# A fixed order of steps for each engine in a cross-attention and feed-forward kernel on eight cores, and eight of twenty copies of transposed probabilities moved to ScalarE

## The chip, the cores and the metric

The kernel runs as one program on the 8 cores of one Trainium2 chip. Each core has a matrix engine (TensorE, PE in the profile), a vector engine (VectorE, DVE), an activation engine (ScalarE, ACT), a general engine (GpSimd, POOL) and a queue engine that issues DMAs (SyncE, SP). There is no traffic between cores: each takes 512 of the 4096 rows. The metric is the device time of the slowest core, in microseconds (us); lower is better.

## The reference

Four layers, each added to `x` (2 x 2048 rows of 512), each on a layer-normed input:

```python
x = x + L0_xattn(layernorm(x), ctx, Wq, Wkv, Wo)      # 16 heads of 32, keys from 154 context rows of 256
x = x + L0_ffn(layernorm(x), W_fc, W_proj)            # y = relu(x W_fc^T)^2 W_proj^T (2048 hidden), then 5 spiking steps on y
x = x + L1_xattn(layernorm(x), ctx, Wq, bq, Wk, bk, Wv, bv)   # one head of 512, softmax(q k^T) v
x = x + (layernorm(x) @ CB^T) * (SCB / 127) + bias
```

The spiking steps are a scan of five threshold updates of `mem = 0.9 mem + y - reset`; their spike count, divided by 5, is the layer's result.

## The kernel before

Each core holds its 512 rows as T = 4 tiles of 128 (index `t`). Nearly every product is done in three passes: an operand is split into a rounded part `hi` and a rest `lo`, and `split_matmul` (lines 91 to 95) adds hi x hi, hi x lo and lo x hi into one PSUM bank. So every matrix product needs an ACT step that makes `hi` (a copy with rounding), then a DVE or POOL step that makes `lo` (a subtraction). The weights come in 44 pieces of 128 x 512 in the order of the list `WEIGHTS`: SP loads piece j into a ring of seven raw buffers, ACT makes `hi` (`weight_hi`), POOL makes `lo` (`weight_lo`), and only then does SP reload that raw buffer.

The stages:

- Start: layer norm "a" of four tiles (DVE statistics, POOL inverse deviation, DVE apply), PE transposes, the first keys and queries.
- First attention: 16 steps `s` = (group `g` of four heads, row tile `t`). For each step PE makes the scores, DVE the row maxima, ACT four exponentials, DVE the reciprocals, POOL the normalisation. When four steps of a group are through, PE transposes the probabilities in NB = 5 blocks, which lie in one of two PSUM banks in turn; DVE copies each block out (`probs_copy`, line 710; 20 copies in all), and PE multiplies them with the values (`values`). Between these come the query products of the next group (`q_part`, four parts each) and the output product of a group (`output_product`).
- Folding and the second norm "b": the second attention's query and key weights are multiplied together (`folded`), the new rows are normed and transposed, and the first two hidden blocks are made in halves.
- Feed-forward: 16 hidden blocks of 128 (`hidden(f)`, 12 matmuls of 512 columns each) and their projections (`project(f, t)`, 3 matmuls each, accumulating in the bank of row tile t). The projections of blocks 0 to 7 follow the hidden blocks one for one; those of blocks 8 to 15 are held until the last hidden block is made.
- Tail: the last held projections, the spiking steps (`neurons`, ten DVE instructions a tile), norm "c", the second attention, norm "d" and the last linear layer, tile by tile in a pipeline of all engines, and the stores.

What sets the order: every engine runs its own instruction stream in program order and waits on semaphores. Up to the end of the feed-forward the order of each stream comes from loops over `s` and `f` with fixed places for the other steps (constants `PT_AT`, `PV_AT`, `WEIGHTS_AT`, `Q_PARTS`). In the tail each engine has a written list (`TAIL_PE`, `TAIL_ACT`, `TAIL_DVE`, `TAIL_POOL`). `TAIL_PE` holds four `keep_busy` entries, 4 + 2 + 4 + 4 = 14 matmuls of ones by ones whose result nobody reads (line 1201). At the start `warm` makes 12 + 2 + 2 such matmuls (line 902).

## Time and profile before

| what | value |
|---|---|
| runs shown, median (lowest to highest) | 219.88 us (219.64 to 220.22) |
| the profiled execution, its own time | 219.22 us |
| its slowest core's span, first to last instruction | 217.7 us |
| around the span (219.22 - 217.7) | 1.5 us |
| spans of the eight cores | 215.5 to 217.7 us |
| PE, DVE, ACT, POOL busy on the slowest core | 92%, 61%, 41%, 51% |

Times in the rows are microseconds from the first instruction of core 1, unless ns is said. A row of the timeline merges neighbouring instructions of one kind: `x8` means eight. The duration of a PE row includes the way through the array, so consecutive matmuls overlap: how fast PE really goes is read from the difference between two start times. "idle before" in square brackets tells how long the engine stood and which instruction released it. PEclk is the granted clock of TensorE, 1.00 being 2.4 GHz and 0.50 being 1.2 GHz.

### The profile page before, as it was taken

To read this page: it belongs to the slowest core of one execution; us is meant where nothing else is said; L and a number is where in the kernel's file an instruction comes from. 1 tells how busy PE (TensorE), PEld (TensorE's weight loads), DVE (VectorE), ACT (ScalarE), POOL (GpSimd) and SP (SyncE) were. 2 spreads that over 40 slices of the span, in tenths; PEclk is the share of its full clock that TensorE was granted. 3 is DMA by queue.
4 is the path that set the end of the run, shared out by engine and by line. 5 is a ranking of instruction groups with operands and counts; after the bars stand their busy time and mean duration, and the time that the engine had idled before them with its cause. 6 is when DMAs were issued, how large, how long until landed. Compare 5 with 4: busy or idle time off the path is not lost.

```text
span 217.7 us, 3864 instructions; the slowest of 8 cores (215.5 to 217.7 us)
## 1 busy us (share of the span) xinstructions
PE 201.0 (92%) x1084; PEld 156.4 (72%) x1084; DVE 132.7 (61%) x252; ACT 90.1 (41%) x252; POOL 111.0 (51%) x133
## 2 busy tenths in 40 slices
PE   7579996997999997999999999999999999999785
PEld 7467564373838756888888888887788888887564
DVE  3693567367874249827754553337657787978752
ACT  2346788667543011655754544454460012222210
POOL 2543559945456003489876774449956111114450
PEclk9999999699999999999999999999999999999999
DMA  6997013308501100036575655530000000000022
GB/s 132 263 317 190 2 48 98 99 0 217 218 3 40 58 0 3 0 88 155 178 160 148 148 145 125 164 98 2 3 0 0 0 3 0 2 2 3 0 96 96
DMA packets 11172, 17.97 MB, mean 83 GB/s; under 512 B 1296, under 2 KB 4240, under 8 KB 11024
## 3 DMA queue, kind: packets, MB, share of 16 engines
q1 hardware_dynamic: 11152, 17.73, 30.0%
q8 instruction: 9, 0.15, 0.3%
q14 instruction: 11, 0.09, 0.1%
HBM read 16.68 MB, written 1.05 MB: 81 GB/s over the span
## 4 chain that ended last, share of the span: by engine, by line
PE 75%; DVE 9%; issue 6%; ACT 3%; POOL 3%; DMA 3%; SPq 0%; DVEq 0%; POOLq 0%; ACTq 0%
PE psum_rows L93 10%; PE psum_rows L94 10%; PE psum_rows L95 10%; PE psum_q L93 6%; PE psum_q L95 5%; PE psum_q L94 5%; PE psum_o L93 4%; PE psum_o L95 3%; PE psum_o L94 3%; PE psum_rows L981 3%; DMA x_rows<-x 3%; ACT exps L527 2%; PE psum_tr L992 2%; PE psum_o L1002 2%; DVE stats L620 2%
## 5 line engine op out<-in xcount | busy, mean ns | idle before, releaser
L379 POOL TENSOR_SCALAR var_eps<-mean_var 128x1 f32<-128x1 f32 x16 | 3.9, 246 | 49.6 <-DVE mean_var L625 49.6
L527 ACT ACTIVATE exps<-psum_rows,minus_max 128x154 f32<-128x154 f32 x64 | 24.1, 393 | 12.1 <-DVE minus_max L702 11.2
L373 POOL TENSOR_TENSOR fc_lo<-raw,fc_hi 128x512 fp32r<-128x512 f32 x16 | 21.8, 1372 | 10.2 <-ACT fc_hi L480 10.1
L417 POOL TENSOR_TENSOR probs<-exps,inv_sum 128x512 f32<-128x512 f32 x16 | 16.6, 1040 | 17.9 <-DVE inv_sum L745 17.9
L93 PE MATMUL psum_rows<-pr_hi,h_hi 128*128 128x512 f32 x64 | 25.2, 394 | 0.0
L94 PE MATMUL psum_rows<-pr_lo,h_hi 128*128 128x512 f32 x64 | 25.0, 391 | 0.0
L95 PE MATMUL psum_rows<-pr_hi,h_lo 128*128 128x512 f32 x64 | 24.9, 390 | 0.0
L373 POOL TENSOR_TENSOR pr_lo<-raw,pr_hi 128x512 fp32r<-128x512 f32 x16 | 21.5, 1348 | 6.5 <-ACT pr_hi L480 6.5
L646 DVE TENSOR_TENSOR h_lo<-hidden_rows,h_hi 128x512 fp32r<-128x512 f32 x16 | 15.0, 936 | 14.1 <-ACT h_hi L583 14.1
L702 DVE TENSOR_REDUCE minus_max<-psum_rows 128x4 f32<-128x616 f32 x16 | 12.7, 797 | 10.1 <-PE psum_rows L981 9.7
L710 DVE COPY pt<-psum_tr 128x512 f32<-128x512 f32 (+1 forms) x20 | 13.0, 683 | 6.9 <-PE psum_tr L992 6.9
L832 DVE SCALAR_TENSOR_TENSOR x_rows<-psum_rows,x_rows 128x256 f32<-128x256 f32 x40 | 14.1, 417 | 3.5 <-PE psum_rows L95 3.3
L594 ACT CAST xt_hi<-psum_tr 128x512 fp32r<-128x512 f32 x8 | 4.7, 586 | 26.3 <-PE psum_tr L1150 26.3
L583 ACT CAST h_hi<-hidden_rows 128x512 fp32r<-128x512 f32 x16 | 9.9, 621 | 12.1 <-DVE hidden_rows L814 12.1
L95 PEld LDWEIGHTS psum_rows<-pr_hi,h_lo 128*128 128x128 f32 x64 | 12.0, 188 | 2.6
L93 PEld LDWEIGHTS psum_rows<-pr_hi,h_hi 128*128 128x128 f32 x64 | 12.0, 188 | 2.6
L93 PE MATMUL psum_o<-xt_hi,fc_hi 128*128 128x512 f32 (+1 forms) x36 | 13.5, 375 | 0.4 <-DVE hidden_rows L814 0.4
L94 PEld LDWEIGHTS psum_rows<-pr_lo,h_hi 128*128 128x128 f32 x64 | 12.0, 188 | 2.5
L93 PE MATMUL psum_q<-xt_hi,fc_hi 128*128 128x512 f32 (+1 forms) x36 | 13.4, 372 | 0.2 <-DVE hidden_rows L814 0.2
L814 DVE SCALAR_TENSOR_TENSOR hidden_rows<-psum_o,hidden_rows 128x512 f32<-128x512 f32 x8 | 5.5, 688 | 12.9 <-ACT hidden_rows L577 12.9
L94 PE MATMUL psum_q<-xt_lo,fc_hi 128*128 128x512 f32 (+1 forms) x36 | 13.3, 370 | 0.0
L95 PE MATMUL psum_o<-xt_hi,fc_lo 128*128 128x512 f32 (+1 forms) x36 | 13.3, 370 | 0.0
(184 smaller groups left out, 525.0 us busy)
## 6 DMA issues: line engine op xcount, KB each, us to landing
raw<-weights SPq DMA_DIRECT2D x44, 256.0 KB, 2.9
x_rows<-x SPq DMA_DIRECT2D x4, 256.0 KB, 4.2
wv_sb<-wv SPq DMA_DIRECT2D x2, 512.0 KB, 8.0
wq_sb<-wq SPq DMA_DIRECT2D x1, 1024.0 KB, 9.5
out<-x_rows SPq DMA_DIRECT2D x3, 256.0 KB, 2.1
wk_sb<-wk SPq DMA_DIRECT2D x1, 512.0 KB, 5.4
wk_sb<-wk SPq DMA_DIRECT2D x1, 384.0 KB, 7.8
bv_rows<-bv SPq DMA_DIRECT2D x1, 256.0 KB, 6.6
```

The costliest lines, as they stand in the source:

```text
L93: nc.tensor.matmul(out, stat[0], mov[0], start=start, stop=False)
L94: nc.tensor.matmul(out, stat[0], mov[1], start=False, stop=False)
L95: return nc.tensor.matmul(out, stat[1], mov[0], start=False, stop=stop)
L373: nc.gpsimd.tensor_tensor(lo, raw[:, j % RAW_RING], hi.bitcast(F32), ALU.subtract).then_inc(w_lo_done, 1)
L417: nc.gpsimd.tensor_tensor(first, tile[:, :, 0:P], scale.to_broadcast([P, GH, P]), ALU.mult)
L527: ins = nc.scalar.activation(exps[:, s % 2, h * CTX:(h + 1) * CTX], score_slot(s)[:, h // 2, (h % 2) * CTX:(h % 2 + 1) * CTX], ACT.Exp, bi ...
L583: nc.scalar.copy(h_hi[:, f % HELD], hidden_rows[:, f % 3]).then_inc(h_hi_done, 1)
L646: nc.vector.tensor_tensor(to, source, hi.bitcast(F32), ALU.subtract).then_inc(done, 1)
L702: nc.vector.tensor_reduce(minus_max[:, s], score_slot(s).rearrange("p a (h c) -> p a h c", h=2), AX_X, ALU.max, negate=True).then_inc(max_ ...
L710: nc.vector.tensor_copy(pt[0:SIZE[b], (NB * g + b) % PT_RING], bank(turn)[0:SIZE[b]]).then_inc(tr_done, 1)
L832: nc.vector.scalar_tensor_tensor(out=x_rows[:, t, cols], in0=psum_rows[:, t, cols], scalar=thresholds[n], in1=x_rows[:, t, cols], op0=ALU. ...
L981: mm = nc.tensor.matmul(score_slot(s)[:, two], q[half, g % 2, rows], k[half, g].rearrange("p a n -> p (a n)"), start=(step == 0), stop=(st ...
```

## The change

All loops and tail lists are replaced by four lists that hold every step of the whole kernel, `ORDER_PE`, `ORDER_ACT`, `ORDER_DVE`, `ORDER_POOL`. SP's stream is not touched, and neither is the amount of work, but for the following. The 14 `keep_busy` matmuls of the tail are gone (the 16 `warm` matmuls of the start stay, in the same portions). Blocks 1 and 3 of each group's five transposed probability blocks are copied by ACT, eight copies in all, the other twelve stay on DVE; for that a semaphore `pt_by_act` is added, and who waits for a block's copy asks `evicted(turn)`. Steps are cut finer, so that they can lie apart: `hidden(f, k)` and `project(f, t)` are single steps of three matmuls, `output_product(t, g)` too, `keys` and `keys1` come piece by piece, `neurons(t, n)` one threshold at a time, statistics and moments apart. The lists are far too long to print; the stretches that the prediction speaks of:

```diff
-TAIL_PE = [("project", 0, 0, 8), ("project", 1, 0, 8), ("project", 2, 0, 6), ("turn_c", 0), ("project", 3, 0, 1),
-           ("project", 2, 6, 8), ("project", 3, 1, 3), ("scores", 0), ("project", 3, 3, 5), ("turn_c", 1),
-           ("project", 3, 5, 8), ("turn_p", 0), ("scores", 1), ("keep_busy", 4), ("turn_c", 2), ("values", 0), ("keep_busy", 2), ("turn_p", 1),
-           ("keep_busy", 4), ("scores", 2), ("keep_busy", 4), ("turn_c", 3), ("values", 1), ("turn_p", 2), ("scores", 3), ("turn_d", 0), ("values", 2),
...
+COPIED_BY_ACT = (("p", 0, 1), ("p", 0, 3), ("p", 1, 1), ("p", 1, 3), ("p", 2, 1), ("p", 2, 3), ("p", 3, 1), ("p", 3, 3))
+ORDER_PE = [("warm", 12), ("turn", "a", 0), ("warm", 2), ("turn", "a", 1), ("warm", 2), ("keys", 0), ("turn", "a", 2),
+    ("turn", "a", 3), ("first", 0, (0, 1)), ("first", 0, (2,)), ("keys", 1, 0), ("first", 1, (0, 1, 2)), ("scores", 0),
+    ("scores", 1), ("q", 1, 0), ("q", 1, 1), ("q", 1, 2), ("keys", 1, 1), ("keys", 1, 2), ("scores", 2), ("q", 1, 3),
+    ("scores", 3), ("values_first",), ("values_rests",), ("q", 2, 0), ("scores", 4), ("q", 2, 1), ("q", 2, 2),
+    ("scores", 5), ("q", 2, 3), ("scores", 6), ("turn_probs", 0, 0), ("turn_probs", 0, 1), ("scores", 7), ("q", 3, 0),
+    ("q", 3, 1), ("turn_probs", 0, 2), ("scores", 8), ("turn_probs", 0, 3), ("q", 3, 2), ("scores", 9), ("q", 3, 3),
...
+    ("hidden", 11, 1), ("hidden", 10, 3), ("project", 8, 0), ("hidden", 11, 2), ("hidden", 11, 3), ("hidden", 12, 0),
+    ("hidden", 12, 1), ("hidden", 12, 2), ("hidden", 12, 3), ("hidden", 13, 0), ("hidden", 13, 1), ("hidden", 13, 2),
+    ("hidden", 13, 3), ("project", 9, 2), ("hidden", 14, 0), ("hidden", 14, 1), ("hidden", 14, 2), ("hidden", 14, 3),
+    ("project", 9, 0), ("project", 8, 1), ("hidden", 15, 0), ("hidden", 15, 1), ("hidden", 15, 2), ("hidden", 15, 3),
...
+    ("project", 14, 3), ("project", 15, 3), ("turn_c", 1), ("scores1", 0), ("turn_c", 2), ("turn_p", 0), ("scores1", 1),
+    ("values", 0), ("turn_p", 1), ("scores1", 2), ("turn_c", 3), ("values", 1), ("turn_p", 2), ("scores1", 3),
+    ("values", 2), ("turn_p", 3), ("turn_d", 0), ("values", 3), ("turn_d", 1), ("linear", 0), ("turn_d", 2),
+    ("linear", 1), ("turn_d", 3), ("linear", 2), ("linear", 3), ("linear", 3, 1)]
+ORDER_ACT = [("table",), ("rows_hi", "a", 0), ("rows_hi", "a", 1), ("w_hi", 0), ("w_hi", 1), ("keys_hi", 0, 0),
+    ("rows_hi", "a", 2), ("rows_hi", "a", 3), ("w_hi", 2), ("keys_hi", 0, 1), ("first_q_hi", 0), ("w_hi", 3),
+    ("w_hi", 4), ("w_hi", 5), ("first_q_hi", 1), ("w_hi", 6), ("exp", 0), ("exp", 1), ("keys_hi", 1, 0), ("q_hi", 1),
...
+ORDER_DVE = [("stats", "a", 0), ("moments", "a", 0), ("stats", "a", 1), ("moments", "a", 1), ("stats", "a", 2),
+    ("stats", "a", 3), ("apply", "a", 0), ("moments", "a", 2), ("apply", "a", 1), ("moments", "a", 3),
...
+        def probs_copy(g, b):
+            turn = ("p", g, b)
+            if g >= 2:
+                act.wait_ge(pv_done, g - 1)
+            act.wait_ge(tr_filled, TURNS.index(turn) + 1)
+            nc.scalar.copy(pt[0:SIZE[b], (NB * g + b) % PT_RING], bank(turn)[0:SIZE[b]]).then_inc(pt_by_act, 1)
...
+        def hidden(f, k, half=None):
+            cols = slice(k * P, (k + 1) * P)
+            rows = slice(0, ROWS) if half is None else slice(half * HALF, (half + 1) * HALF)
+            if k == 0:
+                if f >= 2:
+                    pe.wait_ge(sq_done, f - 1)
```

In `ORDER_ACT` the piece `("w_hi", j)` waits for the landing of weight piece j. Before, ACT made pieces 0 and 1 ahead of the first exponentials, and 2 to 7 one by one between the exponentials of steps 2 to 8. In `ORDER_POOL` all normalisations come one after the other, with pieces 0 to 5 of `w_lo` ahead of them, piece 6 behind the first and pieces 7 to 11 behind the last.

## Rows read from the trace of the kernel before

**Rows 1.** The page, busy time by engine.
```profile
PE 201.0 (92%) x1084; PEld 156.4 (72%) x1084; DVE 132.7 (61%) x252; ACT 90.1 (41%) x252; POOL 111.0 (51%) x133
```
**Rows 2.** The cores' spans and mean granted TensorE clock.
```profile
core 1: 217.7 us, clock 0.992
core 2: 215.5 us, clock 1.000
```
**Rows 3.** Chain of work that ended last, pieces: start, duration, what.
```profile
14.90 0.69 PE psum_rows L981 x6
...
52.20 1.06 PE psum_o L1002 x8
53.27 1.06 PE psum_o L1005 x2
54.32 0.62 PE psum_rows L981 x6
...
57.25 1.04 PE psum_tr L992 x8
...
61.39 1.60 ACT exps L527 x8
...
77.77 1.72 PE psum_q L1041 x4
...
96.78 0.48 PE psum_o L93
...
215.18 0.42 DVE x_rows L874
```
**Rows 4.** Timeline of PE: start, duration, line, what, [idle before].
```profile
38.31 0.41 PE L981 MATMUL psum_rows<-k_hi,q_hi 64*128 64x308 f32 x2 [1.97 <-DVE q_lo L646]
...
82.20 2.26 PE L1054 MATMUL psum_q<-k_t,wq_sb 128*128 128x154 f32 x16
...
110.74 0.39 PE L93 MATMUL psum_rows<-pr_hi,h_hi 128*128 128x512 f32 x1
110.97 0.40 PE L94 MATMUL psum_rows<-pr_lo,h_hi 128*128 128x512 f32 x1
...
182.84 0.38 PE L1172 MATMUL psum_o<-ident,probs 128*77 128x128 f32 x2
...
184.59 1.09 PE L1201 MATMUL psum_tr<-ones 128*128 128x128 f32 x8
```
**Rows 5.** Windows: stretch, length, busy of PE, PEld, DVE, ACT, POOL, PEclk, DMA share.
```profile
5.90:13.10 7.20, 4.46 (x34) 3.93 (x34) 5.75 (x11) 2.84 (x6) 4.23 (x8) 1.00 0.98 288
...
38.00:42.00 4.00, 3.69 (x17) 1.50 (x17) 2.04 (x5) 3.22 (x15) 4.00 (x6) 0.61 0.29 72
...
97.00:183.00 86.00, 85.76 (x385) 69.83 (x384) 50.12 (x81) 36.24 (x66) 52.70 (x42) 1.00 0.33 86
183.00:203.00 20.00, 19.57 (x131) 16.74 (x128) 16.68 (x42) 5.19 (x14) 6.03 (x12) 1.00 0.00 2
```
**Rows 6.** Groups by line and shape, the two engines' copies out of PSUM.
```profile
L710 DVE COPY pt<-psum_tr 128x512 f32<-128x512 f32 x16 | 10.6, 684 | 6.9 <-PE psum_tr L992 6.9
...
L520 ACT COPY v_sb<-psum_o 128x512 f32<-128x512 f32 x1 | 0.6, 607 | 0.0
```
**Rows 7.** Timeline of all engines in the start.
```profile
7.07 5.38 SPq L328 DMA_DIRECT2D raw<-weights  x5
...
7.59 0.69 DVE L620 BATCH_NORM_STATS2 stats<-x_rows 128x6 f32<-128x512 f32 x1 [0.98 <-DMA x_rows<-x]
...
13.75 0.37 ACT L491 CAST q_hi<-psum_q 128x256 fp32r<-128x256 f32 x1 [0.55 <-PE psum_q L924]
...
16.59 0.39 ACT L527 ACTIVATE exps<-psum_rows,minus_max 128x154 f32<-128x154 f32 x1 [1.30 <-DVE minus_max L702]
```
**Rows 8.** DMA issues of pieces 2 and 6: count, size, us to landing.
```profile
raw<-weights SPq DMA_DIRECT2D x1, 256.0 KB, 8.8
raw<-weights SPq DMA_DIRECT2D x1, 256.0 KB, 7.5
```

More of the change, by code:

```diff
@@ L459, in add_bias @@
             nc.gpsimd.tensor_tensor(x_rows[:, t], x_rows[:, t], bias_rows[:], ALU.add).then_inc(biased, 1)
-        parts = {"weights": linear_weights, "rstd_c": lambda t: inverse_std("c", t),
-                 "rstd_d": lambda t: inverse_std("d", t), "bias": add_bias}
-        for kind, t in TAIL_POOL:
-            parts[kind](t)
+        parts = {"rstd": inverse_std, "w_lo": weight_lo, "copy_rests": copy_rests, "norm": normalise, "v1_lo": values1_lo,
+                 "divide_scb": divide_scb, "bias_x5": bias_times_steps, "scale_cb": scale_cb, "bias": add_bias}
+        for kind, *which in ORDER_POOL:
+            parts[kind](*which)
     @block.scalar
@@ L491, in product_hi, with keys_hi @@
             nc.scalar.copy(to, source).then_inc(done, 1)
-        def keys_hi(part):
+        def keys_hi(part, two):
             act.wait_ge(k_filled, part + 1)
@@ new lines, in _ @@
+        parts = {"stats": statistics, "moments": norm_moments,
+                 "apply": lambda n, t: norm_apply(n, t, xd if n == "d" else xn), "rows_lo": lambda n, t: rows_lo((n, t), t),
+                 "keys_lo": keys_lo, "first_q_lo": first_queries_lo, "q_lo": queries_lo, "max": maxima, "inv": reciprocal,
+                 "pt": probs_copy, "rests": values_of_rests, "o_lo": outputs_lo, "keys1": keys1, "bv_x5": bv_times_steps,
+                 "values1": values1, "residual1": residual1, "m_lo": folded_lo, "square": square, "h_lo": hidden_lo,
+                 "query_bias": query_bias_step, "x1_x5": residual_times_steps, "neurons": neurons,
+                 "turn_c": lambda t: turn_rows("c", t), "softmax": softmax, "turn_p": turn_p, "inv1": reciprocal1,
+                 "middle": middle, "turn_d": lambda t: turn_rows("d", t), "finish": finish}
@@ L884, in _ @@
+        for kind, *which in ORDER_DVE:
+            parts[kind](*which)
     @block.tensor
@@ L998, in values @@
             pe.wait_ge(*((o_lo_done, g) if g else (v_copied, 1)))
[L999 removed]
+            copied(pe, g)
             for h in range(GH):
@@ L1125, in _ @@
[L1125 to L1126 removed]
             pe.wait_ge(h_lo_done, f + 1)
             weight_ready(pe, "pr", f)
[L1129 to L1141 removed]
+            if f == 0:
+                pe.wait_ge(x1_done, t + 1)
@@ L1201, in keep_busy @@
                 nc.tensor.matmul(psum_turn["d"][:, 0:P], ones[:], ones[:], start=True, stop=True)
-        parts = {"keep_busy": keep_busy, "project": project_held, "turn_c": lambda t: turn_rows("c", t, xn), "scores": scores1, "turn_p": turn_p,
-                 "values": values_out, "turn_d": lambda t: turn_rows("d", t, xd), "linear": linear}
-        for kind, t, *pieces in TAIL_PE:
-            parts[kind](t, *pieces)
+        parts = {"warm": warm, "turn": transpose_rows, "keys": keys, "first": first_product, "q": q_part,
+                 "values_first": values_of_first, "values_rests": values_of_rests, "scores": scores, "turn_probs": transpose_probs,
+                 "values_of": values, "out": output_product, "keys1": keys1, "values1": values1, "folded": folded,
+                 "hidden": hidden, "keep_busy": keep_busy, "project": project, "turn_c": lambda t: turn_rows("c", t, xn),
+                 "scores1": scores1, "turn_p": turn_p, "values": values_out, "turn_d": lambda t: turn_rows("d", t, xd),
+                 "linear": linear}
+        for kind, *which in ORDER_PE:
+            parts[kind](*which)
 def kernel(**inputs):
```

569 lines of the change are left out of this document (226 added, 343 removed), and 3 rows, old and new, of the table ORDER_DVE.

## The prediction, made before the change was run

> **What bounds the kernel now.** I read the busy shares first [rows 1]: PE 92%, no other engine above 61%. That points to PE, but a PE row's duration includes the way through the array, so the share hides standing time. The start times tell the rate: two three-pass matmuls of 512 columns start 0.23 us apart (110.74, 110.97) while each is booked with 0.39 to 0.40 [rows 4]. So one step of three takes 0.70 us, and any stretch can be checked against its number of matmuls. Five dates cut the span: first scores 14.90, first fold 82.20, third hidden block 96.78, the transpose after the last held projection 182.84, the last result's DVE step 215.18 [rows 3, 4].
>
> Feed-forward, 96.78 to 182.84: 120 steps of 0.696 are 83.5, and the two transposes and one score product that lie among them 2.2. The stretch has 86.1, so 0.4 of it is standing. It runs at the full granted clock [rows 5], and nothing can be gained but by leaving work out.
>
> First attention, 14.90 to 82.20, 67.3 long. Its PE work from the chain's pieces [rows 3] and the rate above: 16 scores at 0.62 are 9.9; 12 query parts 8.4; 16 output steps 11.2; 4 value products of a group at 2.1 (1.06 + 1.06) 8.4; 4 products like that of 1.72 6.9; 20 blocks of transposes at some 0.46 (1.04 for eight, less the way through) 9.2; keys and the second half of the first queries about 5.3. Sum 59.3: PE stands for 8 us. The longest wait is before the scores at 38.31, for the low part of the queries [rows 4]; there ACT and POOL had put weight pieces ahead of what PE needed. Right behind it the granted clock goes from 2.4 to 1.2 GHz for a while, mean 0.61 in 38 to 42 [rows 5]; the core that shows no such fall is 2.2 us shorter [rows 2].
>
> Folding, 82.20 to 96.78, 14.6 long: two folds at 2.1 [rows 4], less the way through,, four transposes 1.8, 48 half-wide matmuls at half of 0.23 make 11.6; 3 us of standing.
>
> Tail, 182.84 to 215.1, 32.3 long: its products are 25.0, the fillers 3.1 (14 matmuls, 28 records; eight take 0.93 to the next start [rows 4]), standing about 4.2. The chain passes from DVE to PE and back at nearly every tile.
>
> **The change part by part.** I walk the four lists by hand, each step starting when its engine and its inputs are free, with the durations above.
>
> *Start.* DVE now takes the statistics of tiles 2 and 3 before it applies tile 0. Tile 2's can't begin before 7.59, its landing [rows 7], so tile 0 reaches PE at about 9.5 instead of 6.8, and PE stands from 5.9 on. On ACT the copies of weight pieces 1 and 2 lie ahead of the first keys' second half and of the first queries. The issue of piece 2 begins at 7.07 and it lands 8.8 later [rows 7, 8], at 15.9; behind it come four ACT copies and DVE subtractions of about 0.4 each (one measured at 0.37 [rows 7]) and one of 0.6. First scores at 18.5 instead of 14.90: 3.6 lost. Behind the waiting copy of piece 6, issued last of the five, by 12.4, and landed 7.5 later [rows 7, 8], is the first exponential: 20.4 instead of 16.59 [rows 7].
>
> *Attention.* PE does the first key group and 1.4 of queries before these first scores, so 59.3 - 1.9 = 57.4 are left. What could make it wait is the circle scores, maxima, exponentials, normalisation, two steps deep. In my walk the exponentials of step 4 begin at 30.9, of step 9 at 41.2 and of step 15 at 56.4, where they begin at 61.39 before [rows 3]: they overtake, as weight pieces 0 to 6 are through by then and ACT does no others between them. PE waits once, 0.8 us, ahead of the scores of step 7. The end is 18.5 + 57.4 + 0.8 = 76.7, against 82.20: 5.5 won.
>
> *Eight copies on ACT.* A copy costs DVE 684 ns and ACT 607 [rows 6]: 5.5 us leave DVE, 4.9 go to ACT. ACT has room: 16 steps of four exponentials need 16 x 1.5 = 24 of some 38 us [rows 3], less the overlap, and with queries, copies and outputs about 32. At nothing in the sum, since PE is the bound behind it. Where that cover is missing, each copy lies in the circle: at most +4.9; at best, since DVE gets the maxima out earlier, -1. I take 0.
>
> *Folding.* The residuals of tiles 0 and 1 come before the last outputs, so norm b of tile 0 is ready at 75.9, just before PE asks. Work 11.6 and 0.3 of waits: third hidden block at 88.6, against 96.78: 8.2 won.
>
> *Feed-forward.* The same 120 steps and one transpose: 83.9. All waits stay covered in my walk, but two with little room: the low parts of hidden blocks 13 and 14 come from POOL, some 0.7 us before PE asks, since POOL also scales the bias there, which lands late. Last projection done at 172.5. Before, at the same work, 182.84 - 1.9 = 180.9: 8.4 won.
>
> *Tail.* Work without fillers: 25.0 + 1.9 = 26.9. Taking 3.1 of fillers away gains nothing by itself where PE would wait anyway; DVE is busy 16.7 of the 20 us from 183 [rows 5]. Walking DVE's list, its first maximum comes 4 earlier than before, the fourth 10 earlier, as neurons and statistics are out of the way and middle, statistics and apply follow what PE delivers. PE then stands 3.1 (1.7 ahead of the second scores, 0.8 ahead of the last values, the rest small). End of PE: 172.5 + 26.9 + 3.1 = 202.5, against 215.1: 12.6 won.
>
> *What I take off.* PE's standing and thin stretch in the start is longer than that of before (4.46 busy of 7.20 from 5.9 to 13.1, granted clock 1.00 [rows 5]); I expect a fall of the clock to 1.2 GHz on most cores there. A fall cost 2.2 before [rows 2], but here PE waits for landings part of the time: 1.0, between 0 and 4. For some forty hand-overs that my walk makes within 0.2 us: 0.8, between 0 and 3. Left: 12.6 - 1.8 = 10.8. The profiled execution took 219.22, of it 217.7 span and 1.5 around, so it would take 208.4; the median of the runs is 0.66 above it: 209.1.
>
> On the clock the Trainium skill speaks against this change: "TensorE: Matmul & The Clock Gate", section "What's actually happening", says that the throttled rate is the default and activity releases it, so that work whose result nobody reads can pay. The fall behind the wait at 38.31 agrees. By that rule alone the change, which takes fillers out and lengthens the standing at the start, would give part of its gain back, as the third rival works out from rows.
>
> **The rivals.**
>
> *Partial gain: the circle or the supply holds PE.* For it: ACT gets 4.9 more work, the start puts the first exponential 3.8 back, and the weight supply has 0.7 of room in two places. Against it: DVE and POOL have slack in every stretch. If PE stands 8 in the attention as before, the lost 3.6 of the start is not paid back: 219.9 + 3.6 + 1.8 - 2.7 (folding) - 4.4 (tail) = 218.2. Half of it: about 213.5. Late pieces in the feed-forward: up to 4, 213.
>
> *Slower: the tail falls to 1.2 GHz.* Its PE work of 26.9 then takes up to twice as long. Place: from the last projection on, where PE now has gaps of up to 1 us without fillers. Price: +26.9 if it lasts, 236; the kernel is slower than before from 10.8 us of work at the lower clock on, two fifths of the tail. Against it: PE stays busy nine tenths of the tail in my walk, and the clock of before is 1.00 from 183 to 203 [rows 5], though there with the fillers.
>
> *The start falls and stays low.* All PE work from 9.5 to the second scores is some 7 us; at 1.2 GHz it takes 7 more, of which the waits for landings cover 3: 4 instead of 1.0, 212.1.
>
> *The new lists only move the waits.* Then same within 0.3%: the gain of attention and tail would have to be eaten by start and supply.
>
> **How the numbers follow.** Forecast, 206 to 212: 0.62. Partial gain or a low start, 212 to 219.2: 0.27. Within 0.3% (219.2 to 220.5, about what a measurement here can tell from no change): 0.03. Slower: 0.08, most of it the tail's clock. The low end, 205.5, is the walk without what I took off (207.3), less 1 for the copies and 0.8 for a wait less. The high end, 215, takes in half a circle and a low start.
>
> **What would show each step.** First scores near 18.5, the first exponential near 20.4, DVE's apply of tile 0 near 8.9; the first fold at 76 to 78 and the wait of PE for queries gone; third hidden block at 88 to 90, 0.23 us between matmuls up to the last projection near 172.5 to 174; no fillers, the last result about 30 us behind it, granted clock 1.00 in the tail. I am wrong if PE waits for exponentials at step after step, if it waits for `lo` pieces in the feed-forward, or if the tail's clock falls.

## The result and the profile after

The changed kernel takes 212.24 us (median of four runs, 210.02 to 215.1) against 220.05 us of before in the same job: the ratio is 0.955, interval 0.9516 to 0.9584. Ratios are formed from fast runs alone: that of after leaves out its two runs above 214 us (with them the medians give 0.964), those of e2, e9 and e11 one run each (233.82, 242.71 and 232.8 us, with cores at a mean clock of 0.82), and that of e5 two (224.14 and 224.15 us) that look like its others. The profiled execution of after (214.19 us, 1.5 of it around the span of 212.7) is one of the two long ones, and its length comes from a single wait that is shown below. The forecast was 209.1 us, 205.5 to 215.0.

The first two lines of the page answer to [rows 1], the third is the granted clock in 40 slices (9 is full speed), the next two are the chain's shares by engine and two groups: line, engine, operation, busy time and mean, idle time before and its releaser.

```profile
span 212.7 us, 3940 instructions; the slowest of 8 cores (206.5 to 212.7 us)
...
PE 199.1 (94%) x1056; PEld 156.7 (74%) x1056; DVE 122.0 (57%) x244; ACT 93.4 (44%) x260; POOL 109.9 (52%) x133
...
PEclk9759999999999999999999999999799999999999
...
PE 75%; DMA 6%; issue 6%; DVE 5%; POOL 3%; ACT 2%; SPq 1%; DVEq 0%; POOLq 0%; ACTq 0%
...
L601 ACT ACTIVATE exps<-psum_rows,minus_max 128x154 f32<-128x154 f32 x64 | 24.0, 396 | 3.6 <-DVE minus_max L727 3.6
...
L170 PE MATMUL psum_q<-xt_hi,fc_hi 128*128 128x512 f32 (+1 forms) x36 | 14.5, 402 | 3.8 <-POOL fc_lo L454 3.8
```

The exponentials stand 3.6 us for the maxima where the page of before has 11.2 (12.1 with other waits): the circle of scores, maxima, exponentials and normalisation runs closer. Two things are new. The clock is low in slices 2 and 3 and again in slice 29, and PE stands 3.8 us for a `fc_lo` of POOL. The cores differ more than before, where all lay between 215.5 and 217.7:

```profile
core 1: 209.6 us, clock 0.984
...
core 3: 206.5 us, clock 0.992
...
core 5: 212.7 us, clock 0.976
```

The five dates that the prediction used, on core 3 (timeline of PE, and DVE for the last):

```profile
18.10 0.41 PE L958 MATMUL psum_rows<-k_hi,q_hi 64*128 64x308 f32 x2
...
77.85 0.56 PE L1031 MATMUL psum_q<-k_t,wq_sb 128*128 128x154 f32 x3
...
89.38 0.47 PE L170 MATMUL psum_o<-xt_hi,fc_hi 128*128 128x512 f32 x1
...
173.05 0.39 PE L172 MATMUL psum_rows<-pr_hi,h_lo 128*128 128x512 f32 x1
...
203.88 0.42 DVE L848 SCALAR_TENSOR_TENSOR x_rows<-x_rows,psum_q 128x256 f32<-128x256 f32 x1 [0.98 <-PE psum_q L172]
```

They are first scores, first fold, third hidden block, last projection, last result. Every kernel of this study can be laid beside the others by these dates, one core each; the runs are told further down.

| kernel, core | first scores at | to first fold | to third hidden block | to last projection | to last result |
|---|---|---|---|---|---|
| before, core 1 (clock falls near 39 us) | 14.90 | 67.3 | 14.6 | 85.8 | 32.6 |
| before, core 2 (clock stays) | 14.34 | 65.7 | 14.6 | 85.8 | 32.6 |
| after, core 3 | 18.10 | 59.7 | 11.5 | 83.7 | 30.8 |
| after, core 5 | 18.89 | 59.7 | 11.5 | 89.2 | 30.8 |
| e1 bias loaded early, core 3 | 18.37 | 59.7 | 11.5 | 83.7 | 30.8 |
| e2 and 14 more warm matmuls, core 3 | 18.05 | 59.7 | 11.6 | 83.6 | 30.9 |
| e3 e1 with tail fillers, core 1 | 19.08 | 59.7 | 11.5 | 83.6 | 33.6 |
| e4 e1, all copies on DVE, core 3 | 18.95 | 63.9 | 11.5 | 83.8 | 30.7 |
| e5 before without fillers, core 1 | 14.73 | 65.6 | 14.6 | 85.8 | 32.4 |
| e5, core 2 (clock falls near 38 and in the tail) | 14.86 | 68.6 | 14.6 | 85.8 | 36.3 |
| e6 before, eight copies on ACT, core 6 | 14.54 | 67.2 | 14.4 | 85.8 | 32.5 |
| e7 e4 with the copies later, core 3 | 18.00 | 60.2 | 11.6 | 83.8 | 30.7 |
| e8 e1 with the start of before, core 3 | 14.69 | 62.8 | 11.7 | 83.6 | 30.9 |
| e9 before, pieces later, core 2 | 14.67 | 68.7 | 14.6 | 85.8 | 32.6 |
| e10 e8 with PE's fold order of before, core 3 | 14.40 | 62.2 | 13.2 | 83.8 | 30.9 |
| e11 e8 with PE's block order of before, core 3 | 14.70 | 62.7 | 11.7 | 85.1 | 30.7 |
| e12 e8 with keys in the start's waits, core 3 | 14.51 | 61.9 | 11.7 | 83.6 | 30.9 |

From core 2 of before to core 3 of after: 3.8 lost in the start, 5.9 won in the attention, 3.0 at the fold, 2.2 in the feed-forward, 1.7 in the tail; 9.1 in all, the 212.98 to 203.88 us of the last result. Some of this is work that has moved across a date, and no gain or loss. In the feed-forward some 1.9 of the 2.2 is a transpose and a score product of the tail, which before stood ahead of its last projection and now stand behind it. In the attention 2.1 us of keys and first queries have gone ahead of the first scores, into the longer start, and a transpose of 0.5 has come in from behind the first fold: 1.6 of the 5.9 and 0.5 of the 3.0 are moved work. PE's idle time between these dates, from core 2 of before to core 3 of after, fell from 3.9 to 0.7 us in the attention, from 2.0 to 0.1 at the fold and from 2.9 to 1.7 in the tail.

### The profile page after: what moved, and what is told of

Same layout as the page of the kernel before. It is cut to its first block, busy times and chain, and to the rows that moved or that the text cites. A ratio compares the mean times of both kernels' runs of the same rounds, so it can differ in the third digit from the quotient of the medians.

```text
span 212.7 us, 3940 instructions; the slowest of 8 cores (206.5 to 212.7 us)
## 1 busy us (share of the span) xinstructions
PE 199.1 (94%) x1056; PEld 156.7 (74%) x1056; DVE 122.0 (57%) x244; ACT 93.4 (44%) x260; POOL 109.9 (52%) x133
## 4 chain that ended last, share of the span: by engine, by line
PE 75%; DMA 6%; issue 6%; DVE 5%; POOL 3%; ACT 2%; SPq 1%; DVEq 0%; POOLq 0%; ACTq 0%
PE psum_rows L170 8%; PE psum_rows L171 8%; PE psum_rows L172 8%; PE psum_q L170 6%; PE psum_q L171 5%; PE psum_q L172 5%; PE psum_rows L958 4%; PE psum_tr L970 4%; DMA bias_rows<-bias 4%; PE psum_o L170 3%; PE psum_o L171 3%; PE psum_o L172 3%; DMA x_rows<-x 3%; DVE x_rows L802 2%; PE psum_o L983 2%
## 5 line engine op out<-in xcount | busy, mean ns | idle before, releaser
L454 POOL TENSOR_TENSOR pr_lo<-raw,pr_hi 128x512 fp32r<-128x512 f32 x16 | 21.3, 1343 | 14.6 <-ACT pr_hi L546 14.6
L683 DVE TENSOR_TENSOR h_lo<-hidden_rows,h_hi 128x512 fp32r<-128x512 f32 x16 | 16.5, 1049 | 11.1 <-ACT h_hi L624 10.8
L170 PE MATMUL psum_q<-xt_hi,fc_hi 128*128 128x512 f32 (+1 forms) x36 | 14.5, 402 | 3.8 <-POOL fc_lo L454 3.8
L787 DVE SCALAR_TENSOR_TENSOR hidden_rows<-psum_q,hidden_rows 128x512 f32<-128x512 f32 x8 | 5.5, 689 | 17.2 <-ACT hidden_rows L618 17.2
L546 ACT CAST pr_hi<-raw 128x512 fp32r<-128x512 f32 x16 | 9.6, 618 | 11.1 <-PE psum_rows L172 11.1
L171 PE MATMUL psum_q<-xt_lo,fc_hi 128*128 128x512 f32 (+1 forms) x36 | 13.9, 385 | 0.0
L172 PE MATMUL psum_q<-xt_hi,fc_lo 128*128 128x512 f32 (+1 forms) x36 | 13.8, 383 | 0.0
```

What stands on the lines that cost most here:

```text
L170: nc.tensor.matmul(out, stat[0], mov[0], start=start, stop=False)
L171: nc.tensor.matmul(out, stat[0], mov[1], start=False, stop=False)
L172: return nc.tensor.matmul(out, stat[1], mov[0], start=False, stop=stop)
L454: nc.gpsimd.tensor_tensor(lo, raw[:, j % RAW_RING], hi.bitcast(F32), ALU.subtract).then_inc(w_lo_done, 1)
L546: nc.scalar.copy(weight(j)[0], raw[:, j % RAW_RING]).then_inc(w_hi_done, 1)
L683: nc.vector.tensor_tensor(to, source, hi.bitcast(F32), ALU.subtract).then_inc(done, 1)
```

## The experiments

Each ratio is to runs of before made beside the kernel; their medians were 219.53 us (beside e1 to e4), 220.23 (e5 to e8) and 220.32 (e9 to e12). Between kernels of different groups I compare ratios, and turn a difference of ratios into time with 220 us. A ratio's interval is some 0.3% to either side, 0.7 us, so differences near 1 us between kernels lean on the stretches of the table as well, which agree within 0.2 us from core to core where neither the clock nor a landing differs.

### e1: the scale and bias rows loaded early

POOL's row on core 5 of after, the slowest, and on core 3, where PE does not wait:

```profile
140.18 1.52 POOL L511 TENSOR_SCALAR bias_rows<-bias_rows 128x512 f32<-128x512 f32 x1 [3.98 <-DMA bias_rows<-bias]
...
148.45 0.77 PE L170 MATMUL psum_q<-xt_hi,fc_hi 128*128 128x512 f32 x1 [3.78 <-POOL fc_lo L454]
...
135.52 1.52 POOL L511 TENSOR_SCALAR bias_rows<-bias_rows 128x512 f32<-128x512 f32 x1
```

And the same wait in the chain of core 5 (start, duration, what):

```profile
131.68 8.35 DMA bias_rows<-bias
140.18 1.52 POOL bias_rows L511
```

The load took 8.35 us; POOL stood in front of its scaling step for 3.98 of it, with the low parts of the next weight pieces behind, and PE stood for that of hidden block 13; from 148.3 to 151.7 us the clock of this core was 1.2 GHz. In before SP issued the load at about the same time (133.36 on core 1), but POOL asked for it much later and did not wait:

```profile
151.87 1.50 POOL L445 TENSOR_SCALAR bias_rows<-bias_rows 128x512 f32<-128x512 f32 x1
```

It is the new list of POOL that asks before the row is there, while SP's stream was left as it was. SP issues the load ahead of weight piece 40; e1 issues both rows ahead of piece 24.

```diff
-        for j in range(2 * RAW_RING, len(WEIGHTS) - KT):
+        for j in range(2 * RAW_RING, 24):
...
-        for j in range(len(WEIGHTS) - KT, len(WEIGHTS)):
+        for j in range(24, len(WEIGHTS)):
```

> The changed kernel with one edit in SP's stream: the two row loads of scale and bias go out before weight piece 24 instead of before piece 40, so they land some 30 us earlier. My theory (the supply step of the prediction, too small a margin at hidden blocks 13 and 14): in the changed kernel POOL stood before the bias product for the bias to land (landings from 134.9 to 140.0 on the cores), and every low part of a weight piece stood behind it, so that PE took from 83.6 (no wait) to 89.2 us from the third hidden block to the last projection, with a fall of the clock behind the longest wait. Then this kernel takes 83.6 to 83.9 on every core, its slowest core is near 208, the time near 209.3, ratio 0.950 to 0.953, and no run near 214. Rival (the long runs come from something outside the kernel's order): runs near 214 go on, and the ratio stays at 0.955.

Measured: 209.29 us (209.12 to 209.57), ratio 0.9523 (0.949 to 0.9555). Third hidden block to last projection is 83.6 to 83.7 us on all eight cores, where after had 83.6 to 89.2. POOL's row on core 5 has lost its wait:

```profile
136.24 1.52 POOL L511 TENSOR_SCALAR bias_rows<-bias_rows 128x512 f32<-128x512 f32 x1
```

Most of the scatter between the cores of the profiled execution was this one load: their spans are 206.5 to 212.7 us in after and 206.3 to 207.8 in e1. That the other long run of after (215.1 us, not traced) had the same cause is inferred from e1, whose five runs lie within 0.5 us. Every further kernel built on the changed one has this edit.

### e2: the clock in the start

Of windows: stretch, length, busy of PE, PEld, DVE, ACT, POOL, PEclk, DMA share. First core 5 of after, then core 5 of e2.

```profile
8.00:16.00 8.00, 6.77 (x34) 6.78 (x35) 4.45 (x10) 3.73 (x7) 4.17 (x6) 0.57 0.97 308
```

```diff
-ORDER_PE = [("warm", 12), ("turn", "a", 0), ("warm", 2), ...
+ORDER_PE = [("warm", 26), ("turn", "a", 0), ("warm", 2), ...
```

> The kernel with the early bias, and 26 instead of 12 matmuls of ones at the very start, which fill PE's standing from 5.9 to 9. My theory: the granted clock then doesn't fall to 1.2 GHz from 8 or 9 to 12 or 16, the first scores come near 17.7 instead of 18.1 to 19.7, and the whole is 1.0 us shorter than with the early bias alone (between 0.3 and 2). Rival (the start hangs on landings alone): the clock stays up and the first scores come where they came, difference under 0.3.

```profile
8.00:16.00 8.00, 7.68 (x62) 6.84 (x60) 5.64 (x12) 3.91 (x8) 4.25 (x6) 1.00 1.05 306
```

Measured: 208.68 us, ratio 0.9493 (0.9456 to 0.953), 0.6 us less than e1, at the low end of what I expected. The first scores came at 17.5 to 18.6 us on the eight cores, 0.6 earlier on average than in e1. The clock is 1.00 in the start of all eight cores. In after it fell to 1.2 GHz on all eight between 7.8 and 10.9 us, behind the stretch from about 6 to 9.5 in which PE had nothing to do, and came back at 12.4 to 16.0. The fall costs little, since with the full clock PE comes to a wait for a weight piece instead (core 3 of e2, ahead of its second query product; core 3 of after has 0.22 us there):

```profile
16.41 0.36 PE L908 MATMUL psum_o<-xt_hi,wq_hi 128*128 128x256 f32 x1 [0.95 <-ACT wq_hi L546]
```

### e3 and e5: the fillers, put back after and taken out before

```diff
+    ("turn_p", 0), ("scores1", 1), ("keep_busy", 4), ("values", 0), ("keep_busy", 2), ("turn_p", 1),
+    ("keep_busy", 4), ("scores1", 2), ("keep_busy", 4), ("turn_c", 3), ...
```

> The kernel with the early bias, and the 14 filler matmuls of before put back between the tail's steps (4 behind the second scores, 2 behind the first values, 4 behind the second transposed probabilities, 4 behind the third scores). My theory: the fillers are 3.1 us of PE work, about half of it in PE's own waits: 1.0 to 2.0 longer than with the early bias alone, the clock of the tail at full rate in both. Rival (the fillers hold up the clock): the kernel without them shows a fall in its tail and this one doesn't, and this one is shorter. Second rival (they only fill waits): no difference over 0.3.

Measured: 211.87 us (211.72 to 212.04), ratio 0.9639 (0.9607 to 0.9671): 2.6 us more than e1, against fillers of 3.1. The tail grew from 30.8 to 33.6 on core 1, and the clock in it is full with them and without. So in the new order they stand on the path, and my 1.0 to 2.0 was too low: PE has few waits left there for them to fill. The converse, in the old order:

```diff
-... ("scores", 1), ("keep_busy", 4), ("turn_c", 2), ("values", 0), ("keep_busy", 2), ("turn_p", 1),
-           ("keep_busy", 4), ("scores", 2), ("keep_busy", 4), ("turn_c", 3), ...
+... ("scores", 1), ("turn_c", 2), ("values", 0), ("turn_p", 1),
+           ("scores", 2), ("turn_c", 3), ...
```

> The kernel before without the 14 filler matmul groups of its tail; nothing else differs. They take 3.1 us on TensorE. The prediction's step (they stand where TensorE would wait anyway, so by themselves they gain nothing): 219.2 to 219.6 us. What the run that put them back into the changed kernel showed (+2.6 us): 216.8 to 218.0 us. A third way: without them TensorE's granted clock falls in the tail, and the time is well above that of before, by up to some 20 us; the granted clock after 183 us tells that at once.

Measured: 224.15 us (223.78 to 224.54), ratio 1.0187 (1.0161 to 1.0214): longer by some 4 us, with 2% inside the interval. The cores split in two (cores view):

```profile
core 1: 215.6 us, clock 1.000
core 2: 222.6 us, clock 0.953
core 3: 220.9 us, clock 0.961
core 4: 217.1 us, clock 0.992
```

Windows in the tail of core 1, then of core 2:

```profile
core 1: us, PE busy (x) PEld busy (x) DVE busy (x) ACT busy (x) POOL busy (x), PEclk, DMA share, GB/s
...
189.00:203.00 14.00, 11.73 (x66) 9.35 (x67) 11.18 (x23) 3.38 (x9) 4.84 (x8) 1.00 0.01 2
...
core 2: us, PE busy (x) PEld busy (x) DVE busy (x) ACT busy (x) POOL busy (x), PEclk, DMA share, GB/s
...
191.50:205.00 13.50, 12.68 (x45) 10.86 (x45) 7.69 (x20) 2.80 (x8) 3.04 (x6) 0.50 0.00 1
```

On cores 0, 1, 4 and 5, whose clock stays in the tail, the tail takes 32.4 us against 32.6 with fillers: by themselves they cost 0.2 there, as they fill waits. On cores 2, 3, 6 and 7 the clock is 1.2 GHz for 13.7 to 17.1 us and the tail takes 36.1 to 37.4. On the slowest cores the fillers were thus worth some 4 us. In the five other executions four to six cores had a mean clock of 0.969 or less, and not the same ones. The new tail does without, and a likely reason is that its waits are fewer. Core 1 of e5, up to 190 us, then core 3 of e1 up to the same distance (timeline of PE, rows with a wait):

```profile
183.46 0.63 PE L1150 MATMUL psum_tr<-ident,xn 128*128 128x128 f32 x4 [0.65 <-DVE xn L633]
...
186.18 0.41 PE L1172 MATMUL psum_o<-ident,probs 128*77 128x128 f32 x2 [0.70 <-ACT probs L603]
...
186.87 0.31 PE L93 MATMUL psum_q<-m_hi,xt_hi 128*128 128x154 f32 x1 [0.27 <-DVE xt_lo L843]
...
189.60 0.63 PE L1150 MATMUL psum_tr<-ident,xn 128*128 128x128 f32 x4 [0.97 <-DVE xn L633]
```

```profile
173.97 0.63 PE L1071 MATMUL psum_tr<-ident,xn 128*128 128x128 f32 x4 [0.29 <-DVE xn L670]
...
176.47 0.63 PE L1071 MATMUL psum_tr<-ident,xn 128*128 128x128 f32 x4 [0.19 <-DVE xt_lo L819]
...
177.53 0.41 PE L1093 MATMUL psum_o<-ident,probs 128*77 128x128 f32 x2 [0.43 <-ACT probs L637]
```

The last projections begin at 180.67 and 173.29. The first nine microseconds behind them hold 2.6 us of waits in e5 and 0.9 in e1, where the next wait of PE is one of 0.69 at 189.88. That the fewer waits are what keeps the clock is read from these two tails, not tried by itself.

### e4, e7 and e6: who makes the copies, and where they stand

e4 is e1 with all twenty copies on DVE, each of the eight directly behind the copy before it. e7 leaves them on DVE, but behind the next maximum or reciprocal. In the DVE list:

```diff
-    ("pt", 0, 0), ("max", 7), ("inv", 6), ...      ("max", 10), ("pt", 1, 0), ("inv", 9), ("q_lo", 3), ...
+    ("pt", 0, 0), ("pt", 0, 1), ("max", 7), ...    ("max", 10), ("pt", 1, 0), ("pt", 1, 1), ("inv", 9), ("q_lo", 3), ...
```

```diff
+    ("pt", 0, 0), ("max", 7), ("pt", 0, 1), ("inv", 6), ...
+    ("pt", 1, 0), ("inv", 9), ("q_lo", 3), ("max", 11), ("inv", 10), ("pt", 1, 1), ("pt", 1, 2), ...
```

> The kernel with the early bias, and all twenty probability copies on DVE again, each of the eight standing right behind the copy ahead of it in DVE's list. My theory (PE is the bound behind both engines, copies cost nothing in either place): within 0.5 us of the kernel with the early bias. Rival (the copies on ACT are what lets the attention run dense, since DVE has the maxima out earlier): the attention from the first scores to the fold gets 2 to 5 us longer.

> As the run with the eight copies given back to VectorE (213.4 us), but each of the eight stands further back in VectorE's list: behind the next maximum or reciprocal, not directly behind the copy before it. If the 4.1 us came from the place (a copy that waits for TensorE's transposes holds the maximum behind it), most of it goes: 209.3 to 211 us. If it came from VectorE's load and from transposes that wait longer for a single engine, it stays: 212.5 to 214 us.

Measured: e4 213.43 us (212.93 to 213.92), ratio 0.9712 (0.9681 to 0.9743), 4.1 more than e1. e7 209.9 us (209.37 to 210), ratio 0.9533 (0.9512 to 0.9554), against 0.9523 of e1: 0.2 us more, and 0.5 in the attention (60.2 against 59.7 on every core). The same copies on the same engine, and nearly the whole difference is their place; six of the eight have moved, the two of the last group stand as in e4. Timeline of DVE in e4, core 3, and of PE:

```profile
43.98 0.68 DVE L735 COPY pt<-psum_tr 128x512 f32<-128x512 f32 x1
47.10 0.69 DVE L735 COPY pt<-psum_tr 128x512 f32<-128x512 f32 x1 [2.45 <-PE psum_tr L970]
47.71 0.17 DVE L714 RECIPROCAL inv_sum<-weight_sum 128x4 f32<-128x4 f32 x1
47.80 0.66 DVE L683 TENSOR_TENSOR q_lo<-psum_q,q_hi 128x512 fp32r<-128x512 f32 x1
```

```profile
35.94 0.41 PE L958 MATMUL psum_rows<-k_hi,q_hi 64*128 64x308 f32 x2 [0.67 <-ACT exps L601]
...
48.71 0.41 PE L958 MATMUL psum_rows<-k_hi,q_hi 64*128 64x308 f32 x2 [1.27 <-DVE q_lo L683]
...
53.37 1.29 PE L1007 MATMUL psum_q<-ctx_sb,wk_sb 128*128 128x154 f32 x8 [1.22 <-DVE k_t L742]
```

DVE stands 2.45 us in front of a copy whose transposes PE makes later in its own list, and the reciprocal and `q_lo` behind it, which PE needs for its scores, stand with it. It is no lack of DVE time: from 30 to 60 us DVE is busy 20.3 of 30 us in e4, and 23.0 in e7, which is 3.9 us faster by the ratios. Now the copies on ACT without the new order:

```diff
+COPIED_BY_ACT = [("p", g, b) for g in range(NG) for b in (1, 3)]
...
         def probs_by_act(g, b):
+            act.wait_ge(tr_filled, TURNS.index(turn) + 1)
+            nc.scalar.copy(pt[0:SIZE[b], (NB * g + b) % PT_RING], bank(turn)[0:SIZE[b]]).then_inc(pt_by_act, 1)
```

> The kernel before, its order kept, with blocks 1 and 3 of each group copied out of PSUM by ScalarE, behind the exponentials of the step in which VectorE copied them. If VectorE's load holds the circle of scores, maxima, exponentials and copies, eight copies of 684 ns taken off it bring 2 to 4 us (215.5 to 217.5 us), and the time from the first scores to the first folding becomes shorter than the 67.3 us of before on core 1. If the gain of the copies comes only with the new places in the lists (the maxima ahead of the copies), the copies alone do nothing: 219 to 220 us. If ScalarE holds the circle (its exponentials follow each other with waits of under 1 us), 0.607 us for each of eight makes it up to 4.9 us longer: up to 224.5 us.

Measured: 221.88 us (221.58 to 222.3), ratio 1.0083 (1.0063 to 1.0104): some 1.8 us longer, clear of no change but under 2%. On the cores whose clock stays in the attention (2, 3, 5 and 6) the stretch from first scores to first fold is 67.1 to 67.2 us against 65.7 in before; on the four where it falls it is 68.6 to 70.3. The waits of PE say why (core 3):

```profile
36.64 1.07 PE L1011 MATMUL psum_tr<-ident,probs 128*128 128x128 f32 x8 [1.66 <-ACT pt L535]
...
48.75 1.06 PE L1011 MATMUL psum_tr<-ident,probs 128*128 128x128 f32 x8 [0.89 <-ACT pt L535]
...
60.18 1.06 PE L1011 MATMUL psum_tr<-ident,probs 128*128 128x128 f32 x8 [1.01 <-ACT pt L535]
```

The copy stood behind the four exponentials of its step, and PE's next transposes need its bank.

### e8, e2 and e12: what the start costs

e8 gives e1 the old order of the first 30 us on four engines; e12 then moves two parts of the later keys into PE's waits.

```diff
-    ("warm", 2), ("keys", 0), ("turn", "a", 2), ("turn", "a", 3), ("first", 0, (0, 1)), ("first", 0, (2,)), ("keys", 1, 0), ("first", 1, (0, 1, 2)), ("scores", 0), ("scores", 1),
+    ("warm", 2), ("turn", "a", 2), ("keys", 0), ("first", 0, (0, 1)), ("first", 0, (2,)), ("turn", "a", 3), ("scores", 0), ("first", 1, (0, 1, 2)), ("scores", 1), ("keys", 1, 0),
...
-    ("first_q_hi", 1), ("w_hi", 6), ("exp", 0), ("exp", 1), ("keys_hi", 1, 0), ...
+    ("rows_hi", "a", 3), ("w_hi", 1), ("exp", 0), ("first_q_hi", 1), ("exp", 1), ("w_hi", 2), ("keys_hi", 1, 0), ...
```

> The changed kernel with the early load of the bias, and with the order of before in its first 30 us on TensorE, ScalarE, VectorE and GpSimd: the second block of rows isn't held back, and weight pieces 2 to 6 are prepared one by one between the exponentials. The first scores come near 15 us instead of near 18.5. If TensorE's work is dense from there on, the time falls by what the start gives: 206 to 208 us. The rival: the pieces of the weights then stand between the exponentials (six pieces on ScalarE), the queries of the second turn come later, and the circle of the attention gives back the 3.5 us: 209 to 211 us, with the first folding at the same date as in the run with the early bias.

Measured: 208.33 us (207.95 to 209.69), ratio 0.9474 (0.9447 to 0.9501), 1.1 us less than e1 by the ratios, 1.0 by the slowest cores of the two profiles and 0.5 on core 3. The first scores came 3.7 earlier (14.69, 18.37) and 3.1 of that went again in the attention (62.8, 59.7), as PE has more left to do behind its first scores; the clock stays at 1.00. The new start therefore lost some 1 us, and e2 lays 0.6 on its clock. e8 also has weight pieces 2 to 6 between the exponentials again, as in before, and PE has no wait for a `q_lo` behind its first scores.

```diff
-    ("turn", "a", 3), ("scores", 0), ("first", 1, (0, 1, 2)), ("scores", 1), ("keys", 1, 0), ("q", 1, 0), ("q", 1, 1), ("q", 1, 2), ("keys", 1, 1), ("keys", 1, 2),
+    ("turn", "a", 3), ("keys", 1, 0), ("scores", 0), ("keys", 1, 1), ("first", 1, (0, 1, 2)), ("scores", 1), ("q", 1, 0), ("q", 1, 1), ("q", 1, 2), ("keys", 1, 2),
```

> The same base with two parts of the later keys' product (four matmul pairs each, some 0.5 us each) moved into waits of TensorE in the start: one ahead of the first scores (a wait of 1.1 us there), one behind them (0.6 us), both work that TensorE otherwise does at 17 to 19 us. If TensorE is the bound from the first scores on, each filled wait comes off the end: 207.2 to 207.9 us in place of 208.3. If the first scores are what holds the circle, the first part delays them and nothing is won: 208.2 to 208.8 us.

Measured: 207.42 us (206.93 to 207.6), ratio 0.9424 (0.9393 to 0.9455), the fastest kernel of the study, 1.1 below e8 by the ratios. PE's timeline in e8 and then in e12, core 3:

```profile
14.69 0.42 PE L957 MATMUL psum_rows<-k_hi,q_hi 64*128 64x308 f32 x2 [0.81 <-DVE q_lo L682]
...
15.71 0.36 PE L907 MATMUL psum_o<-xt_hi,wq_hi 128*128 128x256 f32 x1 [0.32 <-DVE xt_lo L674]
```

```profile
13.54 0.69 PE L891 MATMUL psum_tr<-ctx_sb,wk_sb 128*128 128x154 f32 x4
14.51 0.41 PE L957 MATMUL psum_rows<-k_hi,q_hi 64*128 64x308 f32 x2 [0.28 <-DVE q_lo L682]
```

Half a microsecond of the wait ahead of the scores is filled, the scores are not later, and the attention is 0.9 shorter (61.9).

### e9: the weight pieces out of the way, in the old order

```diff
-WEIGHTS_AT = {2: 2, 4: 3, 5: 4, 6: 5, 7: 6, 8: 7}
+WEIGHTS_AT = {2: 2, 4: 3, 8: 4, 9: 5, 10: 6, 11: 7}
```

> The kernel before with weight pieces 4 to 7 prepared two to three steps of the attention later (steps 8 to 11 in place of 5 to 8), so that ScalarE's conversion and VectorE's copies of step 7 have none of them in between. In before five of eight cores show 1.2 GHz for 3.4 us from about 38 us, right behind a wait of 1.97 us of TensorE, and reach the first folding 1.4 to 1.9 us later than the three that don't. If the pieces make that wait, it goes and the fall with it: first folding at about 80.2 us on all cores in place of 82, time 217 to 218.5 us. If it is VectorE's own order (copies and low parts ahead of the maxima) the wait stays, the fall too, and the time is 219 to 220.5 us; a new wait behind the later pieces can make it longer.

Measured: 222.15 us (median), ratio 1.0114 (1.006 to 1.0168): longer, clear of no change but under 2%. Core 2 of before, then core 2 of e9:

```profile
37.69 0.41 PE L981 MATMUL psum_rows<-k_hi,q_hi 64*128 64x308 f32 x2 [1.98 <-DVE q_lo L646]
```

```profile
37.53 0.41 PE L981 MATMUL psum_rows<-k_hi,q_hi 64*128 64x308 f32 x2 [1.45 <-DVE q_lo L646]
...
49.12 0.41 PE L981 MATMUL psum_rows<-k_hi,q_hi 64*128 64x308 f32 x2 [1.20 <-DVE q_lo L646]
...
54.97 1.29 PE L1030 MATMUL psum_q<-ctx_sb,wk_sb 128*128 128x154 f32 x8 [2.02 <-DMA wk_sb<-wk]
```

The wait near 38 shrank only from 1.98 to 1.45, so pieces 4 to 7 made a quarter of it. The rest is not tried by itself; since e8 has the pieces back and not the wait, it lies in the order of the other steps. In return PE now stands 0.6 to 2.6 us on seven of the eight cores for the second attention's key weights: the raw buffers come free later, so SP's reloads and what it issues behind them come later. A fall near 38 is left on one core of eight (core 0), and others came, between 50 and 60 us, on cores 1, 2, 5 and 7.

### e10 and e11: PE's order alone at the fold and in the feed-forward

```diff
-("turn", "b", 0), ("folded", 0), ("turn", "b", 1), ("folded", 1), ("hidden", 1, 0, 0), ("turn", "b", 2), ("turn", "b", 3), ...
+("folded", 0), ("turn", "b", 0), ("turn", "b", 1), ("folded", 1), ("turn", "b", 2), ("turn", "b", 3), ("hidden", 0, 0, 0), ...
```

> The fastest kernel so far (early bias, start of before: 208.3 us; first folding to third hidden block 11.7 us) with TensorE's order of before in that stretch: fold, two tiles turned, fold, two tiles turned, then the first two hidden blocks by halves. VectorE's, ScalarE's and GpSimd's lists stay. Before had 14.6 us there. If TensorE's order makes the difference of 2.9 us, the stretch becomes 14 to 14.6 us and the time 210.6 to 211.2 us. If the order of the other engines (normalization of the second block of rows, the low parts of the folded keys ahead of each other) makes it, the stretch stays near 12 and the time is 208.3 to 209 us.

Measured: 209.12 us (208.86 to 210.6), ratio 0.9521 (0.9483 to 0.9558), 1.0 more than e8 by the ratios. From first scores to third hidden block it is 75.4 on core 3 against 74.5. PE waits 0.69 for a normed tile:

```profile
82.51 1.08 PE L876 MATMUL psum_tr<-ident,xn 128*128 128x128 f32 x8 [0.69 <-DVE xn L670]
```

The fold's own stretch is 14.6 in before, 13.2 in e10 and 11.7 in e8. The 1.4 between the first two come with the other engines' lists: core 2 of before waits 0.74, 0.59 and 0.31 us for `xn` there. Of the 1.5 between the last two, 0.6 is moved work, as e10 turns tile 0 behind the first fold again and its attention is 0.6 shorter, and 0.9 is PE's order.

```diff
-("hidden", 3, 2), ("project", 0, 1), ("hidden", 3, 3), ("project", 0, 2), ("hidden", 4, 0), ("project", 1, 1), ...
+("hidden", 2, 0), ..., ("hidden", 2, 3), ("project", 0, 0), ..., ("project", 0, 3), ("hidden", 3, 0), ...
```

> The same base with TensorE's order of before for the hidden blocks 2 to 15 and the projections: whole hidden block, then the four projections of the block two before it, and the last eight blocks' projections row tile by row tile. Third hidden block to last projection took 85.8 us in before and takes 83.6 us here. If TensorE's order makes the 2.2 us, the time is 210.3 to 210.7 us. If it is the supply of the low parts by GpSimd and their order, which stay, nothing comes back: 208.1 to 208.7 us. A third way: ScalarE's and VectorE's lists stand in the order of the interleaved projections and hold more than before's did: over 211 us.

Measured: 209.53 us (median), ratio 0.9521 (0.9488 to 0.9553), 1.0 more than e8. The stretch is 85.1 in place of 83.6, and its largest wait is on POOL again, for hidden block 13 (PE's timeline, core 3):

```profile
142.95 0.47 PE L164 MATMUL psum_q<-xt_hi,fc_hi 128*128 128x512 f32 x1 [0.87 <-POOL fc_lo L448]
```

With all eight held projections behind the last hidden block, PE asks for block 13 before POOL, which scales bias and codebook there, has made its low part. In the new order projections 8 and 9 of some tiles lie in between. What e11 brings back is thus a wait of its own and not the 2.2 of before, most of which was moved work.

No run gives the attention alone its old order. That its lists take away PE's idle time there is read from the rows before and after; e4, e8 and e9 test single parts of it.

## Why the prediction was right, and where it was not

*Start.* First scores were foreseen at 18.5 and came at 18.08 to 19.73 on the eight cores. The first half of the way is as foreseen: DVE's apply of tile 0, put near 8.9, began at 8.80 on core 3, behind tile 2's statistics, and PE had the tile at 9.48. The second half is not. The sum went by the landing of piece 2, 15.9, and the steps behind it. On core 3 the piece landed at 15.06 and the last of those steps ended at 17.41, and PE came to the scores only at 18.10, having worked since 9.48 with one wait of 0.22, part of it at 1.2 GHz: its own work set the date, and that it fell so near 18.5 is in part luck. The first exponential was put at 20.4, behind the landing of piece 6. It began 1.7 us behind the first scores on all cores of after, as in before; piece 6 had landed at 17.93 on core 3. That step was wrong, without a consequence, as exponentials did not hold PE there.

*Clock in the start.* A fall on most cores, price 1.0: it came on all eight, and e2 measures 0.6. The 2.2 that the prediction read for the fall of before was too high: cores 1 and 2 differ by 2.2 in their span, but by 1.6 in the attention (67.3 against 65.7), and the rest was there at the first scores already (14.90 against 14.34).

*Attention.* From first scores to fold 58.2 was foreseen, 59.7 came. The wait is right: one, foreseen as 0.8 ahead of the scores of step 7, and 0.68 there in after and in e1. So are the dates of the exponentials: 30.9, 41.2 and 56.4 for steps 4, 9 and 15, and 30.7, 41.8 and 57.5 on core 3 of after. The mis-sized term is PE's work, 57.4, which was 59.0. It is the price of 0.70 for a step of three matmuls, read where such steps follow each other: the 28 query and output steps of the attention, between products of other kinds, took 22.2 us on core 3 of after, 0.79 each, where the sum has 19.6. For the same reason "PE stands for 8 us" in before was read too high. Its idle time there was 3.9 us, core 1 lost 1.6 more to the clock, and the rest of the 8 was work. So the new order took away 3.2 us of standing and not 7. The cause given for the wait near 38 us of before, weight pieces ahead of what PE needed, holds for 0.5 of its 2.0 us as far as e9 shows.

*Eight copies on ACT at nothing.* Right for this order: e7, which makes them on DVE at other places, costs 0.2 by the ratios. But the bound "each copy lies in the circle" spoke of the engine alone. The place in the list decides: 4.1 us for a copy queued ahead of a maximum or of `q_lo` (e4), and ACT copies in the old order make the kernel 1.8 us longer (e6).

*Folding.* 11.9 foreseen, 11.5 measured, of which PE was idle 0.1.

*Feed-forward.* 83.9 foreseen, 83.6 to 83.7 where POOL does not wait. The margin of 0.7 us for hidden blocks 13 and 14, "since POOL also scales the bias there, which lands late", was the right place. In the sum it was costed at nothing, and only the first rival had it ("Late pieces in the feed-forward: up to 4, 213"). The landing scatters from core to core (134.9 to 140.0 us), and on six of eight cores of the profiled execution it cost 1.2 to 5.5 us. PE thus waited for a `lo` piece in the feed-forward, which the prediction names as a sign of being wrong. This is the term that separates the measured median from the forecast: with the load moved (e1) the kernel takes 209.29 us. The 212.24 us lie inside the range of 205.5 to 215.0, but just above the 206 to 212 that had the chance of 0.62, in the band of the partial gain that had 0.27.

*Tail.* Third hidden block to the end 113.9 foreseen, 114.5 measured in e1; last projection to last result 30.8 in place of 30.0. Two errors cancel in that: PE's waits were put at 3.1 and were 1.7 (none longer than 0.7), and its work, put at 26.9, took about 29. "Taking 3.1 of fillers away gains nothing by itself where PE would wait anyway" is borne out: 0.2 in the old order on cores with a full clock. What it left out is the other side. Taken out alone they cost 4 us on the slowest core through the clock (e5), and in the new order they would cost 2.6 (e3). New order and removal belong together, and neither number can be had from the filler's 3.1 alone.

*Slower by the tail's clock.* It did not come. The price was too high: 26.9 if the whole tail stays at 1.2 GHz. In e5, where it came, it lasted 13.7 to 17.1 us and cost 3.7 to 4.9. The rule that the prediction weighed is that of the Trainium skill, "TensorE: Matmul & The Clock Gate", section "What's actually happening": the clock is throttled by default, and activity releases it. It agrees with e5, where removing unread work let the clock fall on four cores, and with e2, where more unread work kept it up on all eight. In the tail of the changed kernel it is not borne out as a reason against the change: the page's clock line of after has 9 in every slice of the tail, with no filler.

*The sum.* The walk's end of 202.5 becomes 203.8 with what core 3 of after measured: 0.4 less in the start, 1.5 more in the attention, 0.4 less at the fold, 0.2 less in the feed-forward, 0.8 more in the tail; its last result begins at 203.88. Of the 1.8 taken off for clock and hand-overs, 1.3 thus stood in for terms mis-sized elsewhere, and that e1 (209.29) lies so near 209.1 is in part errors that cancel. Core 1, on which the sum was made, has 207.04 in after and 205.09 in e1.

## What to carry to other kernels

When a kernel runs from written lists, ask of every entry that waits for another engine what stands behind it in its own list: moving six copies further back in one list saved 3.9 us with no work changed. A filler's worth is read in two numbers, the wait it fills and the clock it holds, and both change with the order around it. A small late load in front of the general engine's queue can hold the matrix engine through the weights behind it; issue it long before its use, and look which loads move with it.
